# Rows of the experts' results and of the features numbered lane by lane, seven tiles of a lane side by side in memory

**Profiler page.** The page is one execution under the profiler, slowest core; times in us unless marked ns, Lnnn a source line. Parts: engine busy times, 40 slices in busy tenths (PEclk is TensorE's granted clock), DMA queues, the critical chain, the costliest instruction groups (busy, mean ns, idle before and its releaser), DMA issues.

```text
span 4017.7 us, 98493 instructions
## 1 busy us (share of the span) xinstructions
PE 3054.0 (76%) x11710; PEld 1851.4 (46%) x11711; DVE 2538.9 (63%) x6458; ACT 653.0 (16%) x1347; POOL 2784.6 (69%) x2937
## 2 busy tenths in 40 slices
PE   6799977777777776777777777777777777757993
PEld 3655534444444343444444444443444444446993
DVE  9599955555555555555555555556565656657666
ACT  0699920000000000000000000000000000023551
POOL 0777767777777776777777776777777777616662
PEclk9899988888787888888888888788888888877996
DMA  3200033333333333333333333333333333331226
GB/s 98 65 1 0 1 87 112 112 112 112 112 112 111 111 111 100 113 112 112 112 112 112 111 111 101 108 112 112 112 112 112 111 108 110 94 121 58 91 91 223
DMA packets 205865, 404.52 MB, mean 101 GB/s; under 512 B 59152, under 2 KB 123408, under 8 KB 205648
## 3 DMA queue, kind: packets, MB, share of 16 engines
q0 software_dynamic: 132576, 335.10, 29.1%
q1 hardware_dynamic: 66688, 60.89, 4.6%
q10 hardware_dynamic: 6384, 6.42, 0.5%
HBM read 355.91 MB, written 46.30 MB: 100 GB/s over the span
## 4 chain that ended last, share of the span: by engine, by line
DMA 35%; PE 15%; issue 15%; POOL 14%; DVE 8%; ACTq 7%; DVEq 3%; SPq 1%; POOLq 0%; ACT 0%
DMA gath<-g_rows,tables 34%; POOL records L635 8%; POOL gath L649 6%; ACTq L842 6%; PE bank L1126 5%; PE bank L1245 5%; DVE acc L1617 2%; PE bank L1256 2%; DVEq L1607 2%; DVE selfp L1352 1%; DMA hT_all<-expert_rows 1%; DVE acc L1745 1%; PE bank L1099 1%; PE bank L1233 1%; SPq L507 1%
## 5 line engine op out<-in xcount | busy, mean ns | idle before, releaser
L649 POOL DMA_INDIRECT gath<-g_rows,tables x2346 | 2226.6, 949 | 748.3 <-ACTq L845 543.8
L1126 PE MATMUL bank<-gath,onehot 128*128 x4998 | 1925.9, 495 | 745.0 <-SPq L510 391.7
L1126 PEld LDWEIGHTS bank<-gath,onehot 128*128 128x128 f32 x4998 | 946.5, 226 | 1618.6 <-issue 1588.0
L1617 DVE TENSOR_TENSOR acc<-acc,bank 128x257 f32 x2499 | 1051.8, 421 | 665.9 <-PE bank L1126 468.4
L1529 DVE TENSOR_TENSOR onehot<-bank,tables 128x1152 f32<-128x1152 f32 (+1 forms) x294 | 379.4, 1291 | 497.7 <-PE bank L1126 357.2
L832 ACT COPY misc<-hT_all 128x256 f32 x147 | 59.4, 404 | 2899.2 <-PE bank L1126 2367.6
L635 POOL DMA_INDIRECT records<-selfp x312 | 313.5, 1005 | 195.5 <-DVE selfp L1394 97.9
L1039 PE MATMUL bank<-selfp 128*128 128x512 f16 x1888 | 317.4, 330 | 1.7 <-DVE selfp L1440 1.7
L1039 PEld LDWEIGHTS bank<-selfp 128*128 128x128 f16 x1888 | 178.9, 98 | 139.9 <-ACT selfp L801 15.4
L801 ACT ACTIVATE selfp<-selfp,tables 128x128 f16<-128x128 f16 x472 | 225.7, 478 | 3.4 <-PE bank L1039 3.4
L1440 DVE TENSOR_SCALAR selfp<-gath,selfp 128x782 f16<-128x782 f16 x472 | 204.5, 433 | 0.0
(11 more groups left out here) (299 smaller groups left out, 1855.8 us busy)
## 6 DMA issues: line engine op xcount, KB each, us to landing
gath<-g_rows,tables POOLq DMA_INDIRECT x2346
g_rows<-wg SPq DMA_DIRECT2D x98, 128.0 KB
hT_all<-expert_rows SPq DMA_DIRECT2D x14, 896.0 KB, 11.5
acc<-in_x SPq DMA_DIRECT2D x7, 896.0 KB, 11.1
g_rows<-gath SPq DMA_DIRECT2D x7, 896.0 KB
wg<-in_x SPq DMA_DIRECT2D x49, 128.0 KB
features<-gath SPq DMA_DIRECT2D x7, 896.0 KB, 4.1
out_rows<-selfp ACTq DMA_DIRECT2D x7, 896.0 KB, 9.1
```

The lines of the kernel that those rows point to most:

```text
L649: pool.indirect_dma_start(gath3[:, j % RING, 0:C], None, g_dram[l % 2], bass.IndirectOffsetOnAxis(ap=slot_src[:, j:j + 1], axis=0))\
L1126: pe.matmul(banks[bank_of(b)][:, 0:AW], onehot3[:, b], gath[:, bass.ds(place, AW)], start=True, stop=True).then_inc(summed, 1)
L1617: nc.vector.tensor_tensor(acc[:, row], acc[:, row], banks[bank_of(b)][:, 0:AW], ALU.add)\
```

**Timings so far.**

| what | value |
| --- | --- |
| median of 3 runs | 4019.99 us |
| profiled execution: its own time | 4019.44 us |
| its span | 4017.7 us |
| PE busy | 3054.0 us (76%) |
| VectorE busy | 2538.9 us (63%) |
| GpSimd busy | 2784.6 us (69%) |
| indirect gathers of `gath` from `features` | 104, 969 ns mean on GpSimd |
| indirect scatters to `expert_rows` | 104, 991 ns mean on GpSimd |
| loads `hT_all<-expert_rows` | 14 of 896 KB, 11.5 us to landing (median) |
| stores `features<-gath` | 7 of 896 KB |
| stores `out_rows<-selfp` | 7 of 896 KB, 9.1 us to landing (median) |

**Task.**

```python
h = layernorm(x) @ W_in + b_in
for l in range(3):
    agg = segment_sum(h[src], dst, n) / deg
    h = relu(agg @ W_agg[l] + h @ W_self[l] + b_hid[l])
x = x + h @ W_out + b_out

f = layernorm(x)                                  # features, 6250 x 256
logits = softmax(relu(f @ r_w1 + r_b1) @ r_w2 + r_b2)
top_w, top_i = top_k(logits, 2)                   # 2 of 6 experts
g = softmax(top_w)
y_e = (relu(relu(f @ w1[e] + b1[e]) @ w2[e] + b2[e])) @ w3[e] + b3[e]
x = x + sum over the two chosen e of g * y_e
```

**Change tried.** Row `t * 128 + p` (tile t, lane p) of `features` becomes row `p * 49 + t`, and of `expert_rows`, for each of the two choices k, `k * 6272 + p * 49 + t`. The item numbers that the sort carries are changed to match, so gathers and scatters use the new numbers without other changes. In a store or load of a body, the seven rows of one lane are now neighbours in memory. The input x and the output keep the old order.

```diff
     f_dram = nc.dram_tensor("features", [NT * P, C], F32, kind="Internal").ap()
-    f_tiles = f_dram.rearrange("(t p) c -> p t c", p=P)
+    f_tiles = f_dram.rearrange("(p t) c -> p t c", p=P)
     y_dram = nc.dram_tensor("expert_rows", [ROWS + ETILES * P, C], F32, kind="Internal").ap()
-    y_tiles = y_dram[0:ROWS, :].rearrange("(k t p) c -> p k t c", k=TOP_K, p=P)
+    y_tiles = y_dram[0:ROWS, :].rearrange("(k p t) c -> p k t c", k=TOP_K, p=P)
...
-            pool.iota(item_no.bitcast(I32), [[P, ITEMS]], base=CODE + 1, channel_multiplier=1)\
+            pool.iota(item_no.bitcast(I32).rearrange("p (k t) -> p k t", k=TOP_K),
+                      [[NT * P, TOP_K], [1, NT]], base=CODE + 1, channel_multiplier=NT)\
                 .then_inc(e_consts, 1)
```

**Outcome.** The kernel needs nearly the same time, 0.19% less.

| | before | changed kernel |
| --- | --- | --- |
| median of 14 runs each | 4020.09 us (4015.07 to 4024.07) | 4011.62 us (4008.2 to 4017.59) |
| span of the profiled execution | 4017.7 us | 4009.2 us |
| last stage: first load's transfer to the end | 58.87 us | 50.56 us |

The ratio is 0.9981, with a 95% interval of 0.9974 to 0.9988. The last stage is counted from the start of its first load in the chain (3958.83 us before, 3958.64 us after) to the end of the span. It is 8.31 us shorter, out of 8.5 us between the two spans (one profiled execution of each kernel).

The account below looks back on a forecast made before the run. Transfers were taken to bound the last stage: 31.3 us of loads + 12.7 of stores = 44 instead of 48.6, so 4 to 5 us go, perhaps 1 more from the features' store; forecast 4014.0 us, range 4007.5 to 4019.5.

Parts of the forecast that it names:

- the place: Last stage, 3958.8 to 4017.7 us: transfers bound it and 4 to 5 us go; nothing of the TensorE-paced stage moves.
- the rate: Last stage's transfers: an estimated 410 GB/s for loads in 7 KB runs, against 328 for loads alone before.
- The sum: Last stage until the last load lands: 31.3 us of loads + 12.7 of stores = 44 us, instead of 48.6.
- an edge-list transfer: Kernel start, evidence for longer runs: edge lists in runs of 3,136 bytes move at up to 427 GB/s, 1 KB runs at 347.
- the stores as equal partners: Last stage: about five output stores of 0.917 MB still move before the last load lands, at 360 GB/s, taking 12.7 us.
- a way to lose: Last stage: stores fall behind the loads, the end stays or slips to about 4022 us; slower by over 0.2% 0.05.
- The floor: Last stage: VectorE's 14 groups of 2.87 us take 40 us behind the first load, so at most about 7 us go.
- the extra 1 us from the features: Feature stores beside the router's work: only the first is waited for, which may give 1 us more.

**Why the prediction was right in direction and range, and too low in the gain.**

The prediction was 4014.0 us, within 4007.5 to 4019.5; measured are 4011.62 us, against 4020.09 before, ratio 0.9981 (0.9974 to 0.9988).

**The main cause** is the length of the runs in the last stage's loads. Seven rows of a lane side by side make one run of 7 KB where there were seven of 1 KB, and loads alone then move 428 GB/s (3962 to 3968 us) instead of 349 (3966 to 3972 us before). With the loads alone cut into 1 KB runs again, by gaps between the rows in the buffer and everything else as changed, the kernel took 4021.84 us, beside 4022.39 for the kernel before in the same set (ratio 0.9999), and its last stage 58.69 us: before it is 58.87, changed 50.56. The new order of rows in memory, which is still in place there, therefore accounts for about 0.2 us of the stage's 8.3.

**Right: the place.** The prediction put 4 to 5 of its 6 us in the last stage, where transfers bound the kernel, and none in the expert stage, where TensorE is busy 60.00 of 60.00 us before and after. 8.31 of the 8.5 us between the two spans lie in the last stage.

**Too low: the rate.** The sum took an estimated 410 GB/s for the long runs, from an edge-list transfer that had shown 427 and then less. The loads reached 428. At that rate the 14 loads of 0.917 MB take 30.0 us instead of 31.3, so this term was 1.3 us off. The Trainium skill, "DMA: Bandwidth & Descriptors", section "Where 436 GB/s comes from", gives 435 GB/s as the ceiling of the ports into the on-chip memory; the 428 of the loads alone lie just under it. The same section has about 358 GB/s bind transfers between device memory and on-chip memory; this trace, with 428 on the one core of this program, doesn't agree.

**The step that failed: the stores as equal partners.** The sum let about five stores move ahead of the last load, at 360 GB/s, as they had before, and so had the last load in after 44 us. In the changed kernel the stores fell behind: only 2.17 MB of them, 2.4 stores, moved ahead of the last load (4.62 MB, five stores, before), and that load was in after 37.9 us. A load run of 7 KB meets store runs of 1 KB; in 8 us with both at work (3980 to 3988 us) the loads took 2.67 MB against 0.67 MB, and the stores' median time to landing rose from 9.1 to 13.7 us. The prediction had named this as a way to lose; it was a gain, since VectorE waits for loads and nothing waits for a store until the end, and by then the stores had caught up: the last one lands in 4.1 us, as before.

With the output stored in runs of 7 KB too (its rows then in another order), loads and stores meet on equal terms. Then five stores did move ahead of the last load, which was in after 43.4 us, close to the sum's 44. The last stage took 53.20 us, 2.64 more than with the change, though its last store lands 0.5 us sooner (3.6 against 4.1). Read this way, the stage's 8.31 us split into 5.67 for longer runs on equal terms (58.87 to 53.20) and 2.64 for the larger share of the loads (53.20 to 50.56). The split rests on one profiled execution of each kernel, and the first part holds faster stores as well. Whether a larger share of the loads would gain without the longer runs is not shown: with 1 KB runs throughout, and each store held back by one body, VectorE's waits fell by only 1.4 us and the time was 4022.2 us, ratio 0.9997 (0.9988 to 1.0007), but 3.82 MB of stores still moved ahead of the last load.

The Trainium skill, "DMA: Bandwidth & Descriptors", section "Queues, rings and completion order", has each transfer engine take turns between its queues, a whole packet at a time. The trace agrees as far as longer runs win bytes. By the packets that the profile counts, which are about one per run, it isn't one for one: in the same 8 us 404 packets of loads went through beside 672 of stores. Whether these are the packets meant there, and what sets the proportion, stays open here.

**The floor.** The prediction allowed at most about 7 us, since VectorE's additions take 40 us behind the first load. The stage did fall onto that floor: after the first load VectorE never waits, and 6.26 us of landing, 39.8 of additions and 4.5 for the last store make up its 50.56. The stage gained more than those 7 us because the floor had been reckoned with the old landing of the first load, 7.34 us; that load gained 1.1 us as well. It is also why the last load, 10.7 us sooner (37.9 against 48.6 us), brought 8.3 and not 10.7. A still higher rate would shorten only the first landing and the last store; between them VectorE sets the pace.

**Wrong: the extra 1 us from the features.** The prediction added 1 us for the first store of the features. That store lands in 7.7 us, before 7.6, though the median fell from 4.1 to 3.6. From the first issue of these stores to the first gather of features the trace has 114.3 us, before 114.2. The first store starts right behind the loads of the experts' weights on SyncE's queue; that those held it up was not tested. The 1 us that did not come brought the forecast nearer to the measured time, since the gain in the last stage was put too low; that is luck.

**What to carry to other kernels.**

Where a stage waits for transfers, look at the length of the contiguous run per lane before the number of bytes: renumbering scratch rows so that a lane's rows lie side by side took loads from 349 to 428 GB/s at no cost in instructions. When two streams share the engines, give the long runs to the one that an engine waits for (here 2.6 us of the stage), and check which engine is next: here VectorE's 40 us of additions ended the gain. A gap in the destination alone undoes it.

**What the runs showed of the hardware.**

- A run is as long as the shorter side makes it: with 7 KB contiguous in memory and rows 1,088 bytes apart in the buffer, the loads went back to 12768 packets from 2016, and to 348 GB/s alone.
- With 1 KB runs, loads and stores together moved more (386 GB/s) than loads alone (348). Mixing isn't needed for it: in the changed kernel, stores alone also moved 386 (4000 to 4004 us), and the last store by itself 348 (4006 to 4008 us). What makes the difference is open. With 7 KB runs in both the two were alike (425 together from 3986 to 3992 us, 424 for loads alone from 3968 to 3974).
- A stream of short runs beside one of long runs gets much less than half: 0.67 MB against 2.67 in 8 us, 2.08 against 7.61 in 24 us, and single stores took up to 20.2 us to land, where the longest had been 9.7.
